# Splitting expert weights: who subtracts which piece, in which order, and where ScalarE decodes the rows

## The chip, the cores and the metric

The kernel runs on one core of one Trainium2 chip. The core has five engines that run side by side: TensorE (PE in the profile, with its weight loads as PEld), VectorE (DVE), ScalarE (ACT), GpSimd (POOL) and SyncE (SP), which only starts transfers. They share one on-chip memory in 128 partitions; TensorE writes its results to a second one (`ps`). Engines wait for each other by counters ("semaphores"). The metric is the device time of one execution in microseconds (us).

## The reference

The input is an image of 256 channels and 64x64 pixels, that is 4096 tokens of 256 numbers. Layer 0 is a group norm and an attention of 8 heads. Layer 1 works on tokens: a norm, an attention in which each token keeps its 32 best scores, and a mixture of experts in which each token goes to 2 of 8:

```python
gate_logits = xf @ Wg + bg
top_w, top_i = jax.lax.top_k(gate_logits, TOP_K)
top_w = jax.nn.softmax(top_w, axis=-1)
w_dense = jnp.sum(jax.nn.one_hot(top_i, E, dtype=xf.dtype) * top_w[..., None], axis=1)
out = jnp.zeros_like(xf)
for e in range(E):
    h = jax.nn.gelu(xf @ W1[e] + b1[e], approximate=False)
    out = out + w_dense[:, e:e + 1] * (h @ W2[e] + b2[e])
```

W1 of an expert is 256x1024 and W2 is 1024x256, both in float32.

## The kernel before

The program is a row of stages: group norm and projections, `attention_0` (to about 1460 us of the trace), projections, `attention_1` (1570 to 2510 us), `slot_tables`, and `experts` (2520 us to the end).

**The split in two parts.** TensorE multiplies float32 numbers here as a rounded part and the rest ("hi" and "lo"): each product is three matmuls, hi by hi, hi by lo and lo by hi (`in_parts`). The hi part is a copy in the rounded type, the lo part a subtraction of it from the original. For the weights of an expert ScalarE makes the hi part (`first_part`, L1699) and GpSimd or VectorE subtracts (L1599 or L1753). One expert's two matrices are cut into 8 pieces of 128x512: pieces 0 to 3 are W1, 4 to 7 are W2. `weight_part` gives the raw piece, its hi and its lo.

**Experts.** The tokens are sorted into 39 slots of 256 rows, each with one expert. `x_slots` in the chip's main memory holds for each row the normed token and four numbers more: the expert it chose first, two numbers from which its share follows, and its token number. For each slot, buffer `b` is the slot's number mod 2:

- SyncE loads weights, biases and rows for the slot after next once their buffers are free (`next_loads`).
- TensorE runs `up` (8 blocks of 6 matmuls, through a ring of 4 buffers `hidden`), then `turn` (transposes the next slot's rows, L1646), then `down` (two halves of 24 matmuls; the first half follows the blocks one by one).
- ScalarE applies GELU to each block (L1705) and makes the hi pieces in between.
- VectorE splits each block (`split_h`, L1745 and L1747), splits the next rows (`split_x`, L1736 and L1738), subtracts one weight piece (`second_part`, L1753), then waits for the slot's result, adds the bias (`copy_o`, L1774), decodes the rows' shares and token numbers (`decode`, L1759 to L1766: five small operations) and scales by the share (L1779, two operations of 128x256).
- GpSimd subtracts the other seven pieces: four of the next slot, then starts the two indirect transfers that add the scaled rows to `out` (`add_rows`, L1608), then three pieces of the slot after next.

The order on each engine is the order in which the code is written; nothing reorders it.

**Second attention.** 32 tiles of 128 tokens. For tile n TensorE multiplies weights by values (`values`, 8 chunks of 12 matmuls), transposes weight chunks (`turn`, L1119), and makes scores of tile n+2. VectorE finds each row's best 32 (`take_top`); a short test per row (L1318) says whether that was safe, and TensorE sums the failures over the 128 rows by a matmul (`count_fails`, L1110). VectorE reads the count (L1324), branches on it, masks the weights (`weigh`, L1351, four parts) and norms an earlier tile (`normalise`, L1379 to L1382), whose result TensorE transposes (`turn_norm`, L1126). GpSimd subtracts the lo parts of the weight chunks (L1026).

**The fill.** Early in `attention_0` SyncE fills `x_slots` with zeros in 26 transfers (L428), and it loads the heads from the third on only after they have landed.

## Time and profile before

| | us |
|---|---|
| median of 3 runs | 3305.13 (3303.26 to 3307.56) |
| the profiled execution's own time | 3305.91 |
| its span in the trace | 3304.1 |
| PE busy | 2874.8 (87%) |
| DVE busy | 2530.1 (77%) |
| ACT busy | 2108.3 (64%) |
| POOL busy | 987.7 (30%) |

The span is what the trace covers, and the time of the execution is 1.8 us longer. Busy time counts an instruction from its start to its end, also when it stands still in between: an operation that takes longer than its fellows of the same shape has waited inside. A clock of 1.00 is TensorE's full 2.4 GHz, 0.50 is 1.2 GHz.

### The profile page before, as it was taken

How to read it: one execution, taken by the hardware profiler on the slowest of the kernel's cores; microseconds unless marked ns; L12 is line 12 of the kernel's file. 1: busy time of each engine (PE TensorE's matmuls, PEld its weight loads, DVE VectorE, ACT ScalarE, POOL GpSimd, SP SyncE). 2: the span in 40 equal slices, each digit the busy share in tenths (PEclk: the TensorE clock that was granted, in tenths of full speed). 3: DMA queues.
4: the chain of work that ended last, by engine and by line, in shares of the span. 5: the costliest groups of instructions: out<-in, count | busy, mean ns of one | idle time of the engine just before them, and what ended most of it. 6: DMA issues, size and time to landing. Idle time of an engine off the chain costs nothing. (4 is left out here: it accounts for less than half of the span.)

```text
span 3304.1 us, 58037 instructions
## 1 busy us (share of the span) xinstructions
PE 2874.8 (87%) x18114; PEld 1754.1 (53%) x18114; DVE 2530.1 (77%) x5059; ACT 2108.3 (64%) x2910; POOL 987.7 (30%) x873
## 2 busy tenths in 40 slices
PE   6889999999999999888999999999994776677776
PEld 2412222222222222255888888888884776667766
DVE  7668888888888888657777777777764778888786
ACT  1289988999899998610677777777763333334333
POOL 2200000000000000000444444554444666556655
PEclk9999999999999999999999999999997888888888
DMA  2292100101010100130000000000012554455553
GB/s 106 66 377 112 26 14 15 26 1 27 2 26 1 26 1 1 42 124 12 12 25 21 25 23 23 23 25 25 25 47 98 138 135 134 134 138 139 149 141 83
DMA packets 137687, 212.16 MB, mean 64 GB/s; under 512 B 15744, under 2 KB 118528, under 8 KB 132096
## 3 DMA queue, kind: packets, MB, share of 16 engines
q1 hardware_dynamic: 122944, 190.32, 18.0%
q0 software_dynamic: 14528, 19.40, 3.5%
q8 instruction: 83, 1.36, 0.2%
q14 instruction: 132, 1.08, 0.1%
HBM read 133.49 MB, written 76.19 MB: 63 GB/s over the span
## 5 line engine op out<-in xcount | busy, mean ns | idle before, releaser
L487 ACT ACTIVATE big<-ps,big 128x1024 f32<-128x1024 f32 x1024 | 1068.1, 1127 | 112.6 <-PE ps L585 110.7
L585 PE MATMUL ps<-big 128*128 128x512 f16 x2048 | 557.2, 383 | 17.7 <-DMA big<-qk_scr 13.0
L598 PE MATMUL ps<-big 128*32 128x512 f32 x4096 | 545.3, 604 | 20.3 <-ACT big L475 20.3
L542 DVE TENSOR_TENSOR big<-big 128x1024 f32<-128x1024 f32 x320 | 393.0, 1228 | 192.0 <-ACT big L487 171.1
L585 PEld LDWEIGHTS ps<-big 128*128 128x128 f16 x2048 | 146.6, 97 | 654.7 <-ACT big L487 428.1
L1026 POOL TENSOR_TENSOR w_parts<-extra,w_parts 128x512 fp32r<-128x512 f32 x256 | 343.2, 1346 | 440.8 <-ACT w_parts L1216 437.8
L1599 POOL TENSOR_TENSOR e_parts<-big,e_parts 128x512 fp32r<-128x512 f32 x266 | 355.8, 1672 | 298.1 <-ACT e_parts L1699 298.1
L544 DVE TENSOR_TENSOR big<-big 128x1024 f32<-128x1024 f32 x320 | 397.0, 1241 | 11.0
L1636 PE MATMUL ps<-x_parts,e_parts 128*128 128x256 f32 x624 | 216.0, 346 | 216.4 <-DVE h_parts L1747 214.7
L1705 ACT ACTIVATE ps<-ps,big 128x256 f32<-128x256 f32 x312 | 139.2, 447 | 398.6 <-PE ps L1638 392.8
L451 POOL COPY big<-big 128x512 f32 (+1 forms) x16 | 9.9, 616 | 1202.7 <-DVE big L525 1202.7
L1081 PE MATMUL ps<-v_hi,w_parts 128*128 128x256 f32 x1024 | 303.7, 297 | 0.0
L1200 ACT ACTIVATE big<-ps 128x512 f32<-128x512 f32 x256 | 152.8, 597 | 232.1 <-PE ps L1083 224.2
L1083 PE MATMUL ps<-v_hi,w_parts 128*128 128x256 f32 x1024 | 290.7, 284 | 0.0
L1082 PE MATMUL ps<-v_lo,w_parts 128*128 128x256 f32 x1024 | 290.4, 284 | 0.0
L1304 DVE MAX8 extra<-big 128x8 f32<-128x128 f32 x1024 | 216.9, 279 | 78.8 <-ACT big L1200 76.7
L1636 PEld LDWEIGHTS ps<-x_parts,e_parts 128*128 128x128 f32 x624 | 153.0, 245 | 224.7 <-DVE h_parts L1747 222.4
L1081 PE MATMUL ps<-k_hi,q_parts 128*128 128x512 f32 x512 | 215.8, 422 | 10.7 <-POOL q_parts L1020 10.7
L1351 DVE SCALAR_TENSOR_TENSOR big<-big,extra 128x1024 f32<-128x1024 f32 x128 | 188.9, 1528 | 46.8 <-ACT big L1207 24.5
L1215 ACT ACTIVATE extra<-ps 128x512 f32<-128x512 f32 x256 | 153.0, 598 | 106.8 <-PE ps L1119 99.8
L1753 DVE TENSOR_TENSOR e_parts<-big,e_parts 128x512 fp32r<-128x512 f32 x38 | 159.9, 4209 | 72.9 <-ACT e_parts L1699 72.9
L1699 ACT ACTIVATE e_parts<-big 128x512 fp32r<-128x512 f32 x304 | 177.6, 621 | 54.5 <-DMA big<-w_in 54.4
(200 smaller groups left out, 6109.1 us busy)
## 6 DMA issues: line engine op xcount, KB each, us to landing
big<-w_in SPq DMA_DIRECT2D x78, 1024.0 KB, 7.3
x_slots<-big SPq DMA_DIRECT2D x26, 1360.0 KB, 35.5
big<-qk_scr SPq DMA_DIRECT2D x64, 256.0 KB, 6.5
big<-x_slots SPq DMA_DIRECT2D x39, 260.0 KB, 2.7
qk_scr<-big SPq DMA_DIRECT2D x64, 128.0 KB, 1.9
big<-b_in SPq DMA_DIRECT2D x39, 128.0 KB, 2.3
big<-x_in SPq DMA_DIRECT2D x8, 512.0 KB, 7.9
big<-xT_in SPq DMA_DIRECT2D x4, 1024.0 KB, 10.2
```

Source lines behind the costliest of these rows:

```text
L487: nc.scalar.activation(probs[:, g % RING_P, 2 * (u % 2):2 * (u % 2) + 2, :], ps[:, at:at + 2, :], ACT.Exp, bias=bound[hb]).then_inc(exp_do ...
L542: nc.vector.tensor_tensor(out=tmp[g % 2], in0=a, in1=b, op=ALU.add).then_inc(sum_done, 1)
L544: ch.link(nc.vector.tensor_tensor(out=acc, in0=acc, in1=tmp[g % 2], op=ALU.add))
L585: last = nc.tensor.matmul(ps[:, at + a, :], kst[hb][:, P * k:P * k + P], qst[hb][:, 2048 * half + 512 * (u // (2 * GROUPS)):][:, 0:512], s ...
L598: last = nc.tensor.matmul(ps[32 * j:32 * j + 32, PS_O, :], vh[hb][:, 4 * r + j, :], probs[:, g % RING_P, j, :], start=(r == 0), stop=(r == ...
L1026: nc.gpsimd.tensor_tensor(out=w_lo[c % RING_W], in0=wT[c % 2], in1=w_hi[c % RING_W].bitcast(F32), op=ALU.subtract).then_inc(lo_ready, 1)
L1081: nc.tensor.matmul(out, left_hi, right_hi, start=start, stop=False)
L1082: nc.tensor.matmul(out, left_hi, right_lo, start=False, stop=False)
L1083: return nc.tensor.matmul(out, left_lo, right_hi, start=False, stop=stop)
L1304: ins = nc.vector.max(pieces[:, 8 * g:8 * g + 8], score[:, PIECE * g:PIECE * g + PIECE])
L1599: nc.gpsimd.tensor_tensor(out=lo, in0=raw, in1=hi.bitcast(F32), op=ALU.subtract).then_inc(w_split, 1)
L1636: nc.tensor.matmul(out, left_hi, right_hi, start=start, stop=False)
```

## The change

In words:

- **Experts, weights.** GpSimd subtracts pieces 0 to 5 of the next slot in one row, and then starts the transfers of the slot before; VectorE subtracts pieces 6 and 7, as the last thing in its slot. ScalarE makes one hi piece behind each GELU. `down`, not `up`, waits for VectorE's pieces.
- **Experts, decoding.** The shares and token numbers are worked out by ScalarE behind the eight GELUs, in five small operations; GpSimd casts the token numbers just before its transfers. The rows of `x_slots` that belong to no token carry a dummy number from the fill, so that none has to be made later.
- **Experts, VectorE's order.** The result of slot s-1 is copied at the start of slot s, and its two scalings stand behind blocks 3 and 5 of `split_h`.
- **Experts, biases** have a semaphore each and are loaded at two times.
- **Second attention.** `count_fails` stands one chunk later, behind the last `turn` and the `values` behind it, and the row test is a `tensor_scalar` with two per-row numbers in place of a `scalar_tensor_tensor`.
- **Fill.** 34 transfers of 8 rows for each partition (each row a piece of 1040 bytes in main memory) in place of 26 of one piece of 10,880 bytes for each partition, from a block in which GpSimd writes the dummy numbers.
- `slot_tables` negates `owner` in one more small operation, and the constants for token numbers are shifted to match.

Core of the diff:

```diff
-    FILLS = 26
-    fill = SLOT_ROWS * ROW // P // FILLS
-    zeros = big[5][:, 5184:5184 + fill]
-    assert 5184 + fill <= 8192 and fill * FILLS * P == SLOT_ROWS * ROW
+    FILL = 4 * SQ
+    FILLS = SLOT_ROWS // P // FILL
+    blank = big[5][:, 5184:5184 + FILL * ROW].rearrange("p (r c) -> p r c", c=ROW)
+    assert 5184 + FILL * ROW <= 8192 and FILL * FILLS * P == SLOT_ROWS
...
-            sp.wait_ge(zeros_ready, 1)
+            sp.wait_ge(blank_ready, 2)
             for f in range(FILLS):
-                sp.dma_start(x_slots.rearrange("(p r) c -> p (r c)", p=P)[:, fill * f:fill * f + fill], zeros).then_inc(filled, 16)
-            sp.dma_start(out[S:S + SLOT, :].rearrange("(t p) c -> p t c", p=P),
-                         zeros[:, 0:SQ * C].rearrange("p (t c) -> p t c", c=C)).then_inc(filled, 16)
+                sp.dma_start(x_slots.rearrange("(r p) c -> p r c", p=P)[:, FILL * f:FILL * f + FILL, :], blank).then_inc(filled, 16)
+            sp.dma_start(out[S:S + SLOT, :].rearrange("(t p) c -> p t c", p=P), blank[:, 0:SQ, 0:C]).then_inc(filled, 16)
             sp.wait_ge(filled, 16 * FILLS + 16)
...
-            nc.gpsimd.memset(zeros, 0.0).then_inc(zeros_ready, 1)
+            nc.gpsimd.memset(blank, 0.0).then_inc(blank_ready, 1)
+            pool.wait_ge(blank_ready, 1)
+            nc.gpsimd.tensor_copy(blank.rearrange("p (r t) c -> p r t c", t=SQ)[:, :, :, R_TOK],
+                                  cst[:, C_DUMMY:C_DUMMY + SQ].unsqueeze(1).to_broadcast([P, FILL // SQ, SQ])).then_inc(blank_ready, 1)
...
                 for c in range(LAG, CH):
                     values(n, c - LAG)
-                    if c == CH - 1 and next_turns:
-                        if prev is not None and (not isinstance(prev, int) or prev > 0):
-                            pe.wait_ge(place_step, prev * PLACE_STEPS + (2 - PLACE_STEPS))
-                        count_fails(n + 1, 1 - b)
                     turn(n, b, c)
                 values(n, LAG)
+                if next_turns:
+                    if prev is not None and (not isinstance(prev, int) or prev > 0):
+                        pe.wait_ge(place_step, prev * PLACE_STEPS + (2 - PLACE_STEPS))
+                    count_fails(n + 1, 1 - b)
                 values(n, LAG + 1)
...
-                nc.vector.scalar_tensor_tensor(out=fail[b], in0=eighth, scalar=left, in1=top[b][:, TOPK - 1:TOPK],
-                                               op0=ALU.max, op1=ALU.is_ge).then_inc(fail_ready, 1)
+                nc.vector.tensor_scalar(fail[b], eighth, left, top[b][:, TOPK - 1:TOPK],
+                                        op0=ALU.max, op1=ALU.is_ge).then_inc(fail_ready, 1)
...
+            ch.step(nc.vector.tensor_scalar(owner[:, :], owner[:, :], -1.0, None, op0=ALU.mult))
...
-    DVE_PIECE = HALF - 1
-    POOL_W1, POOL_W2 = range(DVE_PIECE), range(HALF, PIECES)
-    POOL_PIECES = PIECES - 1
+    DVE_PIECES = 2
+    POOL_PIECES = PIECES - DVE_PIECES
+    DECODE_STEPS = 3
...
+    def by_pool(s, n):
+
+        return s * POOL_PIECES + (n + PIECES - POOL_PIECES)
...
+            def next_b2(s, b):
+                sp.wait_ge(o_copied, s + 1)
+                sp.sem_inc(sp_passed, 1)
+                load_b2(expert(bass.ds(s + 1, 1)), 1 - b)
 
             def next_loads(s, b):
 
-                sp.wait_ge(w_split, s * POOL_PIECES + HALF)
+                sp.wait_ge(w_split, by_pool(s, POOL_PIECES))
                 sp.sem_inc(sp_passed, 1)
-                sp.wait_ge(w_split_dve, s + 1)
+                sp.wait_ge(w_split_dve, s * DVE_PIECES + 1)
+                sp.sem_inc(sp_passed, 1)
                 e = expert(bass.ds(s + 2, 1))
                 load_w1(sp, e, b)
-                sp.wait_ge(w_split, s * POOL_PIECES + PIECES)
                 load_w2(sp, e, b)
+                next_b2(s, b)
+                sp.wait_ge(h_done, s * HC + HC)
+                sp.sem_inc(sp_passed, 1)
+                load_b1(expert(bass.ds(s + 2, 1)), b)
...
+                nc.gpsimd.tensor_copy(token, tokenf[b]).then_inc(token_ready, 1)
+                pool.wait_ge(token_ready, s + 3)
+                pool.sem_inc(pool_passed, 1)
                 for t in range(SQ):
-                    pool.indirect_dma_start(out=out, out_offset=bass.IndirectOffsetOnAxis(ap=token[b][:, t:t + 1], axis=0),
+                    pool.indirect_dma_start(out=out, out_offset=bass.IndirectOffsetOnAxis(ap=token[:, t:t + 1], axis=0),
...
-            second_parts(1, 1, POOL_W1)
-            second_parts(1, 1, POOL_W2)
-            second_parts(2, 0, POOL_W1)
-            second_parts(2, 0, POOL_W2)
+            second_parts(1, 1)
+            second_parts(2, 0)
             add_rows(0, 0)
-            second_parts(3, 1, POOL_W1)
-            with pool.Fori(0, PAIRS - 2) as r:
+            with pool.Fori(0, PAIRS - 1) as r:
                 for b in range(2):
-                    second_parts(r * 2 + (b + 3), 1 - b, POOL_W2)
+                    second_parts(r * 2 + (b + 3), 1 - b)
                     add_rows(r * 2 + (b + 1), 1 - b)
-                    second_parts(r * 2 + (b + 4), b, POOL_W1)
-            second_parts(NS - 2, 1, POOL_W2)
-            add_rows(NS - 4, 1)
-            second_parts(NS - 1, 0, POOL_W1)
-            second_parts(NS - 1, 0, POOL_W2)
-            add_rows(NS - 3, 0)
-            add_rows(NS - 2, 1)
-            add_rows(NS - 1, 0)
+            for s in (NS - 2, NS - 1):
+                add_rows(s, s % 2)
             pool.wait_ge(added, 16 * SQ * NS)
...
-                pe.wait_ge(w_split, s * POOL_PIECES + PIECES)
+                pe.wait_ge(w_split, by_pool(s, POOL_PIECES))
+                pe.wait_ge(w_split_dve, s * DVE_PIECES + 1)
...
+            def decode(s, at, b, loads):
+
+                act.wait_ge(x_loaded[b], 16 * loads)
+
+                act.wait_ge(token_ready, s + 1)
+                first, diff, second, tok = (xr[b][:, :, a] for a in (R_FIRST, R_DIFF, R_SECOND, R_TOK))
+                ch = Chain(act, decode_step, s * DECODE_STEPS)
+                ch.step(nc.scalar.activation(dist, first, ACT.Abs, bias=owner[:, at]))
+                ch.link(nc.scalar.activation(tokenf[b], tok, ACT.Copy))
+                ch.link(nc.scalar.activation(same, dist, ACT.Relu, bias=cst[:, C_ALL:C_ALL + 1], scale=-1.0))
+                for t in range(SQ):
+                    nc.scalar.activation(share[b][:, t:t + 1], same[:, t:t + 1], ACT.Identity, bias=second[:, t:t + 1],
+                                         scale=diff[:, t:t + 1]).then_inc(decoded, 1)
+
+            def slot(s, at, b, loads, next_loads):
                 for h in range(HC):
                     gelu(s, b, h, loads)
-                    if w2_next is not None and h % 2:
-                        first_part(s + 1, 1 - b, HALF + h // 2, w2_next)
-                if w1_next is not None:
-                    for n in range(HALF):
-                        first_part(s + 2, b, n, w1_next)
-
-            for h in range(HC):
-                gelu(0, 0, h, 1)
-                if h >= HALF:
-                    first_part(1, 1, h - HALF, 1)
-            for n in range(HALF, PIECES):
-                first_part(1, 1, n, 1)
-            for n in range(HALF):
-                first_part(2, 0, n, 2)
-            with act.Fori(0, PAIRS - 1) as r:
+                    if next_loads is not None:
+                        first_part(s + 1, 1 - b, h, next_loads)
+                decode(s, at, b, loads)
+
+            with act.Fori(0, PAIRS) as r:
                 for b in range(2):
-                    slot(r * 2 + (b + 1), 1 - b, r + (b + 1), r + 2, r + (b + 2))
-            slot(NS - 2, 1, PAIRS, PAIRS + 1)
-            slot(NS - 1, 0, PAIRS + 1)
+                    slot(r * 2 + b, bass.ds(r * 2 + b, 1), b, r + 1, r + (b + 1))
+            slot(NS - 1, slice(NS - 1, NS), 0, PAIRS + 1, None)
...
-            def split_h(s):
+            def split_h(s, between={}):
...
+                    if h in between:
+                        between[h]()
+
+            def second_parts(s, b):
+
+                for n in range(POOL_PIECES, PIECES):
+                    raw, hi, lo = weight_part(e_parts[b], n)
+                    dve.wait_ge(w_hi_ready, s * PIECES + (n + 1))
+                    nc.vector.tensor_tensor(out=lo, in0=raw, in1=hi.bitcast(F32), op=ALU.subtract).then_inc(w_split_dve, 1)
...
+            def copy_o(s, b, loads):
...
-                dve.wait_ge(b_loaded[b], 32 * loads)
+                dve.wait_ge(b2_loaded[b], 16 * loads)
                 nc.vector.tensor_tensor(out=yr[b], in0=ps[:, PS_O, :].rearrange("p (t c) -> p t c", c=C),
                                         in1=b2_t[b].unsqueeze(1).to_broadcast([P, SQ, C]), op=ALU.add).then_inc(o_copied, 1)
-                decode(s, at, b)
-                dve.wait_ge(o_copied, s + 2)
-                for t in range(SQ):
-                    nc.vector.tensor_scalar(yr[b][:, t, :], yr[b][:, t, :], share[b][:, t:t + 1], None, op0=ALU.mult).then_inc(o_scaled, 1)
-
-            DECODE_STEPS = 4
-            dve.sem_inc(added_seen, 1)
-            dve.sem_inc(w_split_dve, 1)
+
+            def scale_o(s, b, t):
+                if t == 0:
+                    dve.wait_ge(decoded, s * SQ + SQ)
+                    dve.wait_ge(o_copied, s + 2)
+                nc.vector.tensor_scalar(yr[b][:, t, :], yr[b][:, t, :], share[b][:, t:t + 1], None, op0=ALU.mult).then_inc(o_scaled, 1)
+
+            def slot(s, b, loads_before, more=True):
+                copy_o(s - 1, 1 - b, loads_before)
+                split_h(s, {3: lambda: scale_o(s - 1, 1 - b, 0), 5: lambda: scale_o(s - 1, 1 - b, 1)})
+                if more:
+                    split_x(s + 1)
+                    second_parts(s + 1, 1 - b)
```

How it moves instructions. First TensorE in the second attention, around the count (`ps<-extra,cst 128x1`); before:

```order
L1083 MATMUL ps<-v_hi,w_parts 128x256
L1149 ISA
L1110 MATMUL ps<-extra,cst 128x1 [waits a1_fail_ready,a1_place_step]
L1116 REGISTER_ALU
L1119 MATMUL ps<-cst,big 128x128 [waits a1_hi_ready]
L1119 MATMUL ps<-cst,big 128x128 x3
L1081 MATMUL ps<-v_hi,w_parts 128x256 [waits a1_lo_ready]
```

and now, in the same tile (the transposes are 12 matmuls further up):

```order
L1084 MATMUL ps<-v_lo,w_parts 128x256
L1085 MATMUL ps<-v_hi,w_parts 128x256
L1153 ISA
L1112 MATMUL ps<-extra,cst 128x1 [waits a1_fail_ready,a1_place_step]
L1083 MATMUL ps<-v_hi,w_parts 128x256 [waits a1_lo_ready]
L1084 MATMUL ps<-v_lo,w_parts 128x256
```

The count has moved behind four transposes and one chunk of 12 matmuls.

VectorE's end of a slot in the loop of the experts, before (`e_parts` is the weight piece, `big<-ps,big` the copy of the result, 128x2 the decoding, 128x256 the scalings):

```order
L1753 TENSOR_TENSOR e_parts_54<-big,e_parts_54 128x512 [waits ffn_w_hi_ready]
L1773 ISA [waits ffn_added_seen,ffn_o_ready]
L1774 TENSOR_TENSOR big<-ps,big 128x512 [waits ffn_b_loaded0]
L1759 ISA
L1759 SCALAR_TENSOR_TENSOR big<-big,owner 128x2
L1761 SCALAR_TENSOR_TENSOR big<-big,cst 128x2
L65 REGISTER_ALU
L1763 TENSOR_TENSOR big<-big 128x2 [waits ffn_decode_step]
L1764 SCALAR_TENSOR_TENSOR big<-big 128x2
L65 REGISTER_ALU
L1766 CAST big<-big 128x2 [waits ffn_decode_step]
L1779 TENSOR_SCALAR big<-big 128x256 [waits ffn_o_copied]
```

and now the middle of a slot (`h_parts` are the blocks):

```order
L1766 TENSOR_TENSOR h_parts<-ps,h_parts 128x256 [waits ffn_h_hi_ready]
L1789 ISA
L1791 TENSOR_SCALAR big<-big 128x256 [waits ffn_o_copied,ffn_decoded]
L1763 REGISTER_ALU
L1764 CAST h_parts<-ps 128x256 [waits ffn_h_done]
L1766 TENSOR_TENSOR h_parts<-ps,h_parts 128x256 [waits ffn_h_hi_ready]
L1763 REGISTER_ALU
L1764 CAST h_parts<-ps 128x256 [waits ffn_h_done]
L1766 TENSOR_TENSOR h_parts<-ps,h_parts 128x256 [waits ffn_h_hi_ready]
L1791 TENSOR_SCALAR big<-big 128x256
```

The scalings now stand among the blocks of the next slot, with no decoding; the weight pieces follow behind `split_x`.

GpSimd in the loop, before:

```order
L1599 TENSOR_TENSOR e_parts_55<-big,e_parts_55 128x512 [waits ffn_w_hi_ready]
L1603 ISA
L1605 REGISTER_ALU [waits ffn_o_scaled]
L1608 DMA out<-big 4352x256 [waits ffn_added]
L1608 DMA out<-big 4352x256
L1598 ISA
L1599 TENSOR_TENSOR e_parts_54<-big,e_parts_54 128x512 [waits ffn_w_hi_ready]
L1598 REGISTER_ALU
```

and now:

```order
L1620 TENSOR_TENSOR e_parts_55<-big,e_parts_55 128x512 [waits ffn_w_hi_ready]
L1624 ISA
L1626 REGISTER_ALU [waits ffn_o_scaled]
L1628 CAST big<-big 128x2 [waits ffn_added]
L1629 REGISTER_ALU
L1632 DMA out<-big 4352x256 [waits ffn_token_ready]
L1632 DMA out<-big 4352x256
L1619 ISA
L1620 TENSOR_TENSOR e_parts_54<-big,e_parts_54 128x512 [waits ffn_w_hi_ready]
```

Before, the transfers stood in the middle of a row of pieces; now they stand between one slot's six pieces and the next slot's.

## Rows read from the trace of the kernel before

**Rows 1.** Busy time, experts stage: PE, PEld, DVE, ACT, POOL, clock, DMA, GB/s.
```profile
2620.00:3304.00 684.00, 479.12 (x3415) 472.08 (x3413) 543.28 (x923) 261.56 (x536) 403.94 (x303) 0.84 0.49 132
```

**Rows 2.** Waits, whole span: waiter, releaser, total us, times, longest.
```profile
PE ps L1636 <- DVE h_parts L1747: 214.7, 38, 6.5
...
PE ps L1110 <- DVE extra L1318: 41.6, 32, 7.6
```

**Rows 3.** Groups by line in the experts stage, DVE.
```profile
L1753 DVE TENSOR_TENSOR e_parts<-big,e_parts 128x512 fp32r<-128x512 f32 x33 | 155.0, 4698 | 67.9 <-ACT e_parts L1699 67.9
...
L1759 DVE SCALAR_TENSOR_TENSOR big<-big,owner 128x2 f32<-128x2 f32 x33 | 78.5, 2378 | 0.0
```

**Rows 4.** Timeline of one expert slot, DVE and POOL: start, us, work.
```profile
2900.04 7.93 DVE L1753 TENSOR_TENSOR e_parts<-big,e_parts 128x512 fp32r<-128x512 f32 x1 [2.09 <-ACT e_parts L1699]
...
2899.63 1.56 POOL L1608 DMA_INDIRECT out<-big  x1 [0.30 <-issue]
...
2900.64 6.78 POOL L1599 TENSOR_TENSOR e_parts<-big,e_parts 128x512 fp32r<-128x512 f32 x5
```

**Rows 5.** Timeline of PE, first and last of 38 turns of an input.
```profile
2538.75 0.60 PE L1646 MATMUL ps<-cst,big 128*128 128x128 f32 x4
...
3273.34 0.60 PE L1646 MATMUL ps<-cst,big 128*128 128x128 f32 x4
```

**Rows 6.** Busy time: after a slot's wait, and the last slot.
```profile
2890.00:2894.20 4.20, 3.97 (x18) 3.97 (x19) 3.68 (x11) 1.44 (x3) 0.00 (x0) 0.50 0.48 108
...
3279.50:3291.50 12.00, 12.00 (x98) 11.70 (x96) 7.85 (x24) 3.58 (x8) 3.11 (x2) 1.00 0.30 33
```

**Rows 7.** Timeline of the experts' first slots, POOL and DVE.
```profile
2538.91 14.72 POOL L1599 TENSOR_TENSOR e_parts<-big,e_parts 128x512 fp32r<-128x512 f32 x11
...
2549.81 2.70 DVE L1779 TENSOR_SCALAR big<-big 128x256 f32<-128x256 f32 x2
```

**Rows 8.** Timeline of ACT in slot 0, and ACT and DVE in the last slot.
```profile
2536.58 0.45 ACT L1705 ACTIVATE ps<-ps,big 128x256 f32<-128x256 f32 x1 [0.89 <-PE ps L1638]
...
2537.48 0.44 ACT L1705 ACTIVATE ps<-ps,big 128x256 f32<-128x256 f32 x1
...
3280.51 0.45 ACT L1705 ACTIVATE ps<-ps,big 128x256 f32<-128x256 f32 x1 [5.97 <-PE ps L1638]
...
3287.49 0.42 DVE L1747 TENSOR_TENSOR h_parts<-ps,h_parts 128x256 fp32r<-128x256 f32 x1
```

**Rows 9.** Timeline of one tile of the second attention: PE, DVE, POOL.
```profile
2108.19 0.28 PE L1083 MATMUL ps<-v_hi,w_parts 128*128 128x256 f32 x1
...
2109.70 0.35 PE L1110 MATMUL ps<-extra,cst 128*128 128x1 f32 x2 [1.23 <-DVE extra L1318]
...
2111.81 0.28 PE L1081 MATMUL ps<-v_hi,w_parts 128*128 128x256 f32 x1
...
2118.79 0.38 PE L1126 MATMUL ps<-cst,row 128*128 128x128 f32 x2
...
2108.42 1.13 DVE L1318 SCALAR_TENSOR_TENSOR extra<-extra 128x1 f32<-128x1 f32 x1
...
2110.09 0.16 DVE L1324 CAST extra<-ps 128x1 int32<-128x1 f32 x1 [0.54 <-PE ps L1110]
...
2111.86 2.31 DVE L1351 SCALAR_TENSOR_TENSOR big<-big,extra 128x1024 f32<-128x1024 f32 x1 [1.61 <-issue]
...
2117.91 0.41 DVE L1381 TENSOR_SCALAR row<-extra,gate 128x256 f32<-128x256 f32 x1
...
2111.80 1.29 POOL L1026 TENSOR_TENSOR w_parts<-extra,w_parts 128x512 fp32r<-128x512 f32 x1 [0.91 <-ACT w_parts L1216]
```

**Rows 10.** Timeline of SP's fill of x_slots, its next load, and DMA behind it.
```profile
170.01 70.91 SPq L428 DMA_DIRECT2D x_slots<-big  x26
...
339.67 0.37 SPq L421 DMA_DIRECT2D big<-qk_scr  x1
...
260.00:280.00 20.00, 19.70 (x128) 4.10 (x126) 16.87 (x18) 16.97 (x18) 0.61 (x1) 1.00 0.48 200
```

95 lines of the change are left out of this document (38 added, 57 removed).

## The prediction

> **What bounds the kernel now.** I read the views in this order: busy time by stage, waits, groups by line, then timelines of single slots and tiles. The reader is to see in the first that the experts stage, where most of the change lies, has no full engine: in 684 us PE is busy for 479, DVE for 543, ACT for 262, POOL for 404, at a mean clock of 0.84 [rows 1]. So it is bound by a chain. The waits name it: PE stood 214.7 us, 38 times, for VectorE's `split_h` [rows 2]. VectorE is late because of two operations that stand still inside: the weight piece L1753 takes 4698 ns on average and the first decoding operation L1759, on 128x2 numbers, 2378 ns; together (155.0 + 78.5) / 33 = 7.1 us per slot [rows 3]. The timeline shows where that time is: L1753 begins at 2900.04 and ends at 2907.97, while GpSimd subtracts five pieces from 2900.64 to 2907.42 [rows 4]. VectorE, with two inputs in the shared memory, got in only after the whole row of five. TensorE's first turn in this stage is at 2538.75 and its last at 3273.34, 37 slots apart: 734.6 / 37 = 19.85 us per slot [rows 5]. After the stand TensorE also runs at clock 0.50 for 4.2 us [rows 6].
>
> The last slot tells what a slot costs without GpSimd's pieces and without the stand: 12.0 us, PE busy throughout, clock 1.00 [rows 6].
>
> **The slot after the change, step by step.** Time 0 is the start of `up` at full clock; the last slot's is 3279.5 [rows 6].
> 1. The first GELU starts at 3280.51, so at 1.0 [rows 8]. ACT now makes one hi piece behind each GELU. In slot 0 it did just that, and two GELUs are 37.48 - 36.58 = 0.9 us apart [rows 8]. So the GELUs start at 1.0 + 0.9h, the eighth at 7.2, and the hi pieces are ready from 2.0 on.
> 2. VectorE splits a block within 0.8 us of the GELU's end (two operations of 0.42 with little between, [rows 8] has one). Blocks 0 to 3 are done at 1.0 + 2.7 + 0.45 + 0.8 = 4.9.
> 3. GpSimd's six pieces start at 2.05. One takes 1.29 us where it runs alone [rows 9], so the borders between them lie at 3.3, 4.6, 5.9, 7.2, 8.5, 9.8.
> 4. The scaling of the last result, behind block 3, meets this run at 4.9. In the first slots GpSimd's run of eleven pieces began after an idle time, as it will now, and VectorE got in between pieces: two scalings took 2.70 us, 1.35 each, one border each [rows 7]. So this one waits to 5.9 and ends at 6.1; blocks 4 and 5 are split by 7.7; the second scaling meets the border that the first moved, 8.7, and ends at 8.8; blocks 6 and 7 are split by 10.4.
> 5. From the end of the last split to the end of `down` the last slot needed 3.5: its last split ends at 3287.49 + 0.42, and PE is busy to within 0.1 of 3291.5 [rows 6, 8]. Slot: 10.4 + 3.5 = 13.9 us.
>
> What lies beside this. `split_x` and VectorE's two pieces (0.7 us each when free, of which [rows 3] shows only the mean) run from 10.4 to 13.2, after GpSimd's run, beside its two transfers and ahead of the next copy. Each of those takes 1.56 us with 0.30 ahead of it [rows 4]; GpSimd is through at 2.05 + 7.8 + 0.4 (cast, VectorE's turns) + 3.7 = 14.0, and its next piece comes at 13.9 + 2.05 = 16.0. ACT's five decoding operations, bounded by 0.2 and by 0.45 us each (a whole GELU, [rows 8]), end by 10.5 at the latest, and ACT is free until 14.9. Nothing on ACT stands behind them but the next GELU. The `down` waits for VectorE's pieces of a slot before, done at 13.2 of that slot. The loads of w1 and w2 for the slot after next are issued after VectorE's second piece, at about 14.7, and needed at 2.0 of the slot after the next: 15 us later. The stage moves 132 GB/s at a share of 0.49 [rows 1], so 269 GB/s at full share, and a slot's 19.85 us x 132 = 2.6 MB need 9.7 us of it: hidden. If that cover went, a slot would still not be under 9.7.
>
> Sum: (19.85 - 13.9) x 37 = 220 us less. Bounds: with no wait at either scaling the last split ends at 8.9 and the slot is 12.4: 276 less; with the scaling held through the run (rival A) 16.7: 117 less. I take 13.9, since [rows 7] is a run that starts in the same way.
>
> A rule of the Trainium skill bears on step 4. The page SBUF — State Buffer, section Who interferes with whom, says that the port pair that VectorE shares with GpSimd is locked for the whole of one instruction and the second to issue blocks until the first has finished. By it VectorE would never wait for more than one piece, which is my 13.9; [rows 7] agrees (1.35 us), [rows 4] does not: 7.9 us across five. Its price for step 4 would be the same whichever way GpSimd's run begins.
>
> Another page of the Trainium skill, Perfetto Trace Analysis, section GPSIMD Engine Instruction, advises to take GpSimd's time from start to start, not from the reported span. Here eleven pieces in 14.72 us are 1.34 each with VectorE's turns in them [rows 7], near the 1.29 that I use.
>
> **The second attention.** In the tile shown PE is done with a chunk at 2108.19 + 0.12, and its count waits to 2109.70, since VectorE's row test, one number per row, took 1.13 us [rows 9]; such waits add up to 41.6 us in 32 tiles [rows 2]. Now PE goes on with a `turn` and a chunk (2111.81 - 2109.70, less 0.2 for the count itself: 1.9) and counts at 2110.2, with the test long done. That takes 1.4 us of standing away, but VectorE reads the count 0.5 us later than before. Then: it needs 2111.86 - 2110.09 = 1.77 us to branch, which brings its first masking to 2112.3; there GpSimd's piece from 2111.80 to 2113.1 holds it, as it held it before (2.31 us), and the masking ends where it ended. So `normalise` still ends at 2117.91 + 0.41 = 2118.3. TensorE comes to `turn_norm` (2118.79 before) 1.4 us earlier, at 2117.4, and waits there for VectorE to 2118.4. The gain is 0.4 us a tile where 1.4 was removed, and in tiles where nothing covered the 0.5, less. I take 0.33 x 30 = 10 us; bounds 0 and 1.37 x 30 = 41.
>
> **The rest.** The fill's last issue ends at 241, and the transfers behind it are over by about 270, since the window from 260 holds 0.48 of full share; the next load of a head is at 339.67 [rows 10]. With rows of 1040 bytes the 34,816 x 1040 bytes = 36 MB at the 269 GB/s of the experts stage need 135 us, from 170 to 305: hidden with 35 us to spare. One more operation in `slot_tables`: 0.2 us. At the end the final decoding (0.6 us) leaves VectorE and a cast comes on GpSimd: 0. Slot 0 gives its hi pieces earlier on ACT: 0 to 1 us. These cancel to 0.
>
> Total: 3305.9 - 220 - 10 = 3076 by the profiled execution, whose own time is 0.8 above the median: 3075 us.
>
> **The rivals.**
> A. *VectorE is held through the whole run.* Were GpSimd's run to behave as in [rows 4], the scaling at 4.9 would end at about 10.0; then blocks 4 and 5, the second scaling, blocks 6 and 7 (3.5 us) to 13.2, and the slot is 16.7. For it: all the stands of 7 and 8 us. Against: each of these runs began in the shadow of a transfer started by GpSimd (2899.63 + 1.56 reaches past 2900.64), and the new run starts two us after the transfers. 3305 - 3.15 x 37 - 10 = 3178.
> B. *The whole wait in the second attention comes back.* If VectorE's masking starts in time, 41 instead of 10: 3044. Against: the path through `turn_norm` above.
> C. *TensorE's clock, and slower than before.* The new slot has several short waits of up to 1.3 us instead of one long one. If these sufficed to keep the clock at 0.50, 96 matmuls at the 3.97 / 18 = 0.22 us of [rows 6] and the turn are 21.6 us a slot: 1.75 x 37 = 65 slower, 3360 with the 10 taken off. It decides from a slot of 20.3 us on. Against: the 1.23 us wait of [rows 9] is followed by matmuls of 0.28, the length of full clock.
>
> **How the numbers follow.** Forecast 0.68, A 0.17, B 0.10, C 0.05. The forecast's own range is 3019 (12.4 us a slot) to 3100. The range for 8 in 10 reaches from 3012 to 3180, up to A's price and partly to B's with shorter slots. Within 0.2% (6.6 us, about what a measurement of this kernel can tell from no change) lies only a slot between 19.9 and 20.3: 0.01, taken from C. Slower is the rest of C: 0.04. Faster 0.95.
>
> **What the profile will show.** Right: turns of TensorE 13 to 14.5 us apart; a clock of 0.95 or more in the stage; scalings of 0.35 to 1.4 us; weight pieces on VectorE of 0.7; the wait at the count gone and a wait of about 1 us at `turn_norm` for `normalise`; no wait for weights. Wrong: a scaling of 4 us or more (A); tiles shorter by 1.3 us (B); the clock at 0.50 (C); PE waiting for weights, or the third head's load later than 340.

## The result: 3058 us, and the profile after

| | before | after |
|---|---|---|
| median, us | 3305.08 | 3058.18 (3055.59 to 3060.49, 4 runs) |
| ratio, 95% interval | | 0.9252 (0.9236 to 0.9268) |
| profiled execution, its span | 3305.91, 3304.1 | 3058.74, 3056.9 |
| PE, DVE, ACT, POOL busy | 2874.8, 2530.1, 2108.3, 987.7 | 2815.3, 2325.8, 2149.9, 930.8 |

3075 was predicted, inside a range of 3012 to 3180; the time came out 17 us lower.

The experts stage by busy time, the columns of [rows 1]:

```profile
2540.00:3020.00 480.00, 445.48 (x3561) 430.80 (x3560) 412.37 (x819) 321.45 (x764) 389.03 (x321) 1.00 0.73 202
```

TensorE is busy for 93% of it instead of 70%, at clock 1.00 instead of 0.84. Its turns, second and last of the stage, to be read with [rows 5]:

```profile
2527.34 0.49 PE L1661 MATMUL ps<-cst,big 128*128 128x128 f32 x2
...
3024.38 0.49 PE L1661 MATMUL ps<-cst,big 128*128 128x128 f32 x3
```

They are 37 slots apart: 497.04 / 37 = 13.43 us per slot, where it was 19.85. (There are 39 turns in the stage; the 2538.75 of [rows 5] is the second as well, not the first, so that the 37 slots of the prediction are the same ones.) The groups by line that answer to [rows 3], VectorE's scaling and weight pieces:

```profile
L1791 DVE TENSOR_SCALAR big<-big 128x256 f32<-128x256 f32 x71 | 76.3, 1074 | 0.0
L1776 DVE TENSOR_TENSOR e_parts<-big,e_parts 128x512 fp32r<-128x512 f32 x72 | 46.2, 683 | 0.0
```

A scaling takes 0.34 us where it is alone (two in the last slot), so 1.07 means that it waited about 0.7 us, one border; the weight pieces wait for nothing. The timeline of one slot (start, duration), which begins with the first `up` matmul at 2762.62 and ends with the next slot's at 2776.09:

```profile
2763.54 0.45 ACT L1719 ACTIVATE ps<-ps,big 128x256 f32<-128x256 f32 x1 [3.68 <-PE ps L1653]
...
2767.48 1.09 DVE L1791 TENSOR_SCALAR big<-big 128x256 f32<-128x256 f32 x1
...
2770.07 1.05 DVE L1791 TENSOR_SCALAR big<-big 128x256 f32<-128x256 f32 x1
...
2772.28 0.42 DVE L1766 TENSOR_TENSOR h_parts<-ps,h_parts 128x256 fp32r<-128x256 f32 x1
...
2773.95 1.28 DVE L1776 TENSOR_TENSOR e_parts<-big,e_parts 128x512 fp32r<-128x512 f32 x2
...
2764.62 7.62 POOL L1620 TENSOR_TENSOR e_parts<-big,e_parts 128x512 fp32r<-128x512 f32 x6 [1.43 <-ACT e_parts L1713]
...
2773.18 1.55 POOL L1632 DMA_INDIRECT out<-big  x1 [0.80 <-POOL big L1628]
2775.04 1.61 POOL L1632 DMA_INDIRECT out<-big  x1 [0.31 <-issue]
2778.09 7.63 POOL L1620 TENSOR_TENSOR e_parts<-big,e_parts 128x512 fp32r<-128x512 f32 x6 [1.44 <-ACT e_parts L1713]
```

GpSimd's run of six starts 1.4 us after the last transfer was issued, and both scalings get in at a border of it. From its issue such a transfer needs 3.9 us in the median until it has landed, so it is still under way when the run starts.

The second attention, waits of TensorE (total us, times, longest), which answer to [rows 2], and the groups of the row test and the masking in 1700 to 2500 us:

```profile
PE ps L1128 <- DVE row L1383: 26.9, 31, 4.8
...
PE ps L1112 <- DVE extra L1320: 7.6, 1, 7.6
```

```profile
L1353 DVE SCALAR_TENSOR_TENSOR big<-big,extra 128x1024 f32<-128x1024 f32 x108 | 148.5, 1426 | 39.2 <-issue 39.2
...
L1320 DVE TENSOR_SCALAR extra<-extra 128x1 f32<-128x1 f32 x27 | 7.4, 273 | 1.0
```

The wait at the count is gone but for the first of 7.6 us (41.6 before), and at `turn_norm` there are now 26.9 us, where the kernel before had 6.1 in two waits. The masking that follows the count in one tile:

```profile
2102.42 1.29 POOL L1028 TENSOR_TENSOR w_parts<-extra,w_parts 128x512 fp32r<-128x512 f32 x1 [0.72 <-ACT w_parts L1218]
...
2103.07 1.72 DVE L1353 SCALAR_TENSOR_TENSOR big<-big,extra 128x1024 f32<-128x1024 f32 x1 [1.61 <-issue]
```

It is held by GpSimd's piece as in the tile of [rows 9], but for a shorter time (1.72 us, there 2.31), since the piece started 0.65 us ahead of it. Of the 32 tiles before, 13 had the first masking held and 18 the second (2.3 us either way), and it took as long in both: from the first masking's start to the end of `normalise`'s 128x256 operation were 6.46 us in the median before, and 5.89 now. From count to count a tile takes 28.21 us, before 28.69 (means of 26 tiles).

**Where the 247.2 us of span went.** 37 slots: -237.6. The first turn of the experts comes 15.2 us earlier (2526.91 before, 2511.68 now): the second attention, with a us or two of chance in it (2511.7 to 2514.1 in seven traces that are alike up to there). From the first turn to the second +3.8 (11.84, now 15.66; but 13.58 in `e3`, which has the same slot 0), and behind the last +1.8 (30.76, now 32.5).

### The profile page after: what moved, and what is told of

It reads as the page before. It is cut to its first block and busy times, and to the rows that moved or that the text cites. A ratio compares the mean times of both kernels' runs of the same rounds, so it can differ in the third digit from the quotient of the medians.

```text
span 3056.9 us, 58736 instructions
## 1 busy us (share of the span) xinstructions
PE 2815.3 (92%) x18114; PEld 1687.2 (55%) x18114; DVE 2325.8 (76%) x4903; ACT 2149.9 (70%) x3123; POOL 930.8 (30%) x875
## 5 line engine op out<-in xcount | busy, mean ns | idle before, releaser
L1028 POOL TENSOR_TENSOR w_parts<-extra,w_parts 128x512 fp32r<-128x512 f32 x256 | 328.7, 1289 | 441.8 <-ACT w_parts L1218 439.0
L1620 POOL TENSOR_TENSOR e_parts<-big,e_parts 128x512 fp32r<-128x512 f32 x228 | 289.6, 1302 | 84.0 <-ACT e_parts L1713 84.0
L1083 PE MATMUL ps<-k_hi,q_parts 128*128 128x512 f32 x512 | 216.1, 422 | 10.6 <-POOL q_parts L1022 10.6
L1651 PE MATMUL ps<-e_parts,h_parts 128*128 128x256 f32 x624 | 187.1, 300 | 35.5 <-DVE h_parts L1766 35.5
L600 PEld LDWEIGHTS ps<-big 128*32 128x32 f32 x4096 | 81.2, 107 | 241.7 <-ACT big L489 133.6
L1353 DVE SCALAR_TENSOR_TENSOR big<-big,extra 128x1024 f32<-128x1024 f32 x128 | 175.5, 1423 | 46.6 <-issue 46.6
L1085 PE MATMUL ps<-k_hi,q_parts 128*128 128x512 f32 x512 | 202.1, 395 | 0.0
L1084 PE MATMUL ps<-k_lo,q_parts 128*128 128x512 f32 x512 | 202.0, 394 | 0.0
```

The costliest lines, as they stand in the source:

```text
L600: last = nc.tensor.matmul(ps[32 * j:32 * j + 32, PS_O, :], vh[hb][:, 4 * r + j, :], probs[:, g % RING_P, j, :], start=(r == 0), stop=(r == ...
L1028: nc.gpsimd.tensor_tensor(out=w_lo[c % RING_W], in0=wT[c % 2], in1=w_hi[c % RING_W].bitcast(F32), op=ALU.subtract).then_inc(lo_ready, 1)
L1083: nc.tensor.matmul(out, left_hi, right_hi, start=start, stop=False)
L1084: nc.tensor.matmul(out, left_hi, right_lo, start=False, stop=False)
L1085: return nc.tensor.matmul(out, left_lo, right_hi, start=False, stop=stop)
L1620: nc.gpsimd.tensor_tensor(out=lo, in0=raw, in1=hi.bitcast(F32), op=ALU.subtract).then_inc(w_split, 1)
```

## The experiments

All are edits of the changed kernel, but for two of the kernel before. The kernel before took 3304 to 3310 us (medians) on the same chips.

**1 to 4. The second attention apart from the experts.** The count at its old place, with the old row test (`e1`) or the new one (`e2`); the new place with the old test (`e3`); and a third place with the new test (`e4`), between the last `turn` and the chunk behind it:

```diff
                     turn(n, b, c)
+                if next_turns:
+                    ...
+                    count_fails(n + 1, 1 - b)
                 values(n, LAG)
-                if next_turns:
-                    ...
-                    count_fails(n + 1, 1 - b)
                 values(n, LAG + 1)
```

> The changed kernel with the second attention as it was before (old place of the count, old row test). Theory (the attention gained only what the path through turn_norm allows, 0.5 us a tile): tiles 28.7 us apart instead of 28.2, whole time 3058 + 15 = 3073 us, expert slots still 13.5 us. Rival (the attention's edit gives nothing and its 15 us come from somewhere else, such as the fill): 3058 us and tiles of 28.2.

> The changed kernel with the count in its old place, ahead of the last turn, but with the new row test of 0.27 us. Theory (with the count behind a turn and a chunk, VectorE gets it too late and TensorE then waits at turn_norm): TensorE waits about 0.35 us at the count and not at turn_norm, tiles of 28.72 - 0.87 = 27.85 us, 3058 - 0.35 x 30 = 3048 us, so faster than with the count moved. Rival (the move is what gives the gain, the test's length does not matter): tiles of 28.7 us, 3073 us.

> The changed kernel with the count one chunk on, but the old row test (1.1 us). Theory (the test is done 1.5 us before TensorE comes to the count there, so its length is covered): tiles of 28.2 us, 3058 us. Rival (the shorter test is what counts): tiles of about 28.7 to 29 us, 3075 to 3080 us.

> The changed kernel with the count between the last turn and the chunk behind it, and the new test. Theory: TensorE comes there 0.4 us later than in the old place, when the test is just done, so it waits at neither place: tiles of 27.5 us, 3058 - 0.7 x 30 = 3037 us. Rival (VectorE's own work bounds the tile once nothing is waited for at the count): tiles of 28.2 us, 3058 us.

| count | row test | tile, us | time, us |
|---|---|---|---|
| old place | old | 28.69 | 3071.23 (3068.99 to 3073.39, 4 runs) |
| old place | new | 27.90 | 3047.27 (3045.72 to 3047.74, 4 runs) |
| new place | old | 28.21 | 3057.45 (1 run) |
| new place | new (the change) | 28.21 | 3058.18 |
| between | new | 27.50 | 3038.24 (3036.32 to 3040.71, 4 runs) |

All four tiles and times came out as the theories said. So all but the second attention, and that is the experts above all, makes 234 of the 247 us. Of the two edits in the attention the test alone would have given 24 us, more than both together: at the new place the test is done in time whichever way it is written, and the later count costs on the other side. TensorE's waits with the count in between:

```profile
PE ps L1112 <- DVE extra L1320: 7.6, 1, 7.6
...
PE ps L1128 <- DVE row L1383: 5.1, 2, 3.9
```

Neither the wait at the count nor the one at `turn_norm` is left: a move of the count must stay within the slack on both sides, and one chunk (1.4 us) was too much.

**5 and 6. What the one border per scaling costs.** In `e5` ScalarE makes both scalings (the edit is a loop of two `activation`s with `share` as their scale, behind the last GELU and ahead of `decode`), and in `e6` they stay on VectorE, behind block 7, where GpSimd's run is nearly over:

```diff
-                split_h(s, {3: lambda: scale_o(s - 1, 1 - b, 0), 5: lambda: scale_o(s - 1, 1 - b, 1)})
+                split_h(s, {7: lambda: [scale_o(s - 1, 1 - b, t) for t in range(SQ)]})
```

> The changed kernel with the two scalings of a slot's result on ScalarE, behind its eighth hi piece and ahead of the decoding, instead of on VectorE between the blocks. Theory (what is left above TensorE's 12 us in a slot of 13.47 are the waits of the scalings for GpSimd's pieces, 1.09 and 1.05 us where one takes 0.34 alone): slots of 12.2 to 12.5 us, 3058 - 1.1 x 37 = 3017 us. Rival (ScalarE's pace of 0.88 us a block, or the transfers, bound the slot): 13.4 us, 3055 us.

> The changed kernel with both scalings on VectorE behind the eighth block, ahead of split_x. Theory (the waits do not matter where TensorE is not waiting for the blocks behind them): the last block is split at 8.9 us of the slot, the scalings wait for a border there, VectorE is through at 13.0: slots of 12.4 to 13.0 us, 3020 to 3040 us. Rival (VectorE's total work with its waits bounds the slot): 13.5 us, 3058 us.

Measured: 3014.25 us (3012.80 to 3015.16, 4 runs), slot 12.29 us; and 3027.63 us (3027.37 to 3029.85, 4 runs), slot 12.62 us. Both theories had the time. The stage with ScalarE scaling:

```profile
2540.00:2980.00 440.00, 439.32 (x3579) 433.49 (x3578) 422.65 (x751) 329.56 (x824) 399.36 (x321) 1.00 0.77 221
```

TensorE is busy for 99.8% of it: the slot is at the floor that TensorE sets. The two borders were worth 1.14 us a slot, 42 us in all, and they were all that kept TensorE waiting.

In `e6` the scalings did not wait for one border, as its theory had it. One slot of it, and GpSimd's pieces (group by line) there and in the changed kernel:

```profile
2768.97 2.68 DVE L1791 TENSOR_SCALAR big<-big 128x256 f32<-128x256 f32 x2
...
2762.13 1.55 POOL L1632 DMA_INDIRECT out<-big  x1 [0.31 <-issue]
2763.14 8.10 POOL L1620 TENSOR_TENSOR e_parts<-big,e_parts 128x512 fp32r<-128x512 f32 x6
```

```profile
L1620 POOL TENSOR_TENSOR e_parts<-big,e_parts 128x512 fp32r<-128x512 f32 x209 | 282.4, 1850 | 0.0
```

```profile
L1620 POOL TENSOR_TENSOR e_parts<-big,e_parts 128x512 fp32r<-128x512 f32 x213 | 270.8, 1303 | 49.5 <-ACT e_parts L1713 49.5
```

The slot is shorter here, so the run begins 0.5 us before the issue of the last transfer is over (2762.13 + 1.55), as in [rows 4], and the first scaling stands 2.42 us, until the run has ended; behind block 7 this costs TensorE little. The pieces tell such a run: each lasts 1.85 us although the next begins 1.25 us after it, so that each is still open for 0.6 us when the next begins. In the changed kernel they last 1.30 us at the same distance. The kernel with ScalarE scaling has runs with the early start too (1.85 us), but there VectorE has nothing in them that they could hold up.

**7. The kernel before, with GpSimd's transfers behind its run.** This is the order of the change, without its other parts:

```diff
                     second_parts(r * 2 + (b + 3), 1 - b, POOL_W2)
-                    add_rows(r * 2 + (b + 1), 1 - b)
                     second_parts(r * 2 + (b + 4), b, POOL_W1)
+                    add_rows(r * 2 + (b + 1), 1 - b)
```

> The kernel before with one edit: GpSimd starts a slot's transfers behind the three pieces of W1, not ahead of them. Theory (a run of GpSimd that does not begin in the shadow of its transfer lets VectorE in at each border, but VectorE then has six small operations in a row that each wait for one border, so the order alone does not help much): no VectorE operation above 2 us, slots of 18 to 20 us, 3240 to 3305 us. Rival (the shadow is what cost the 7 us a slot): slots of 13 to 14 us, 3080 us.

Measured: 3184.59 us (1 run), slot 16.59 us. The time fell between what the theories gave, a miss for both. VectorE's piece (group by line) and ScalarE's waits:

```profile
L1753 DVE TENSOR_TENSOR e_parts<-big,e_parts 128x512 fp32r<-128x512 f32 x34 | 53.1, 1563 | 144.2 <-ACT e_parts L1699 144.2
```

```profile
ACT e_parts L1699 <- DMA big<-w_in: 127.4, 32, 5.2
```

The long stands are gone: 1563 ns where [rows 3] has 4698, and none of 38 above 1.81 us. They are gone since VectorE's operations now meet another run: the one behind the transfers still begins before their issue is over (in one slot at 2817.03, with the issue lasting to 2817.58), but VectorE's piece and its decoding come in the next one, which begins after an idle time. But a second limit stood behind them: ScalarE now waits 4.0 us a slot for the weights to land. The order alone gives 121 us; the other half of the gain is that pieces and loads were dealt out anew.

**8. Slot 0.** The first slots' biases loaded ahead of slot 1's weights:

```diff
+            load_b1(slice(0, 1), 0)
+            load_b2(slice(0, 1), 0)
             load_w1(sp, e, 1)
             load_w2(sp, e, 1)
-            load_b1(slice(0, 1), 0)
-            load_b2(slice(0, 1), 0)
```

> The changed kernel with slot 0's biases loaded ahead of slot 1's weights. Theory (slot 0 lasted 15.7 instead of 11.8 us since ScalarE waited until 2519.3 for biases queued behind two weight transfers): the first GELU about 4 us earlier, 3054 us, slots in the loop unchanged at 13.47. Rival (the weights' transfer then comes late by as much): 3058 us.

Measured: 3055.20 us (1 run); from the first turn to the second 11.18 us instead of 15.66. In the changed kernel ScalarE started late there:

```profile
2519.34 1.28 ACT L1719 ACT_TABLE_LOAD   x1 [30.39 <-DMA big<-b_in]
```

The biases stood in the queue behind 2 MB of weights. The time agrees, though one run can't tell 3 us. But the wait for them is not what the change had added to slot 0. The kernel before, ScalarE and SyncE:

```profile
2531.46 1.28 ACT L1705 ACT_TABLE_LOAD   x1 [27.31 <-PE ps L1638]
2534.15 1.54 ACT L1705 ACTIVATE ps<-ps,big 128x256 f32<-128x256 f32 x4 [1.41 <-DMA big<-b_in]
...
2526.41 0.57 SPq L1561 DMA_DIRECT2D big<-b_in  x1
```

There too SyncE issued the biases behind the two weight transfers (2525.45 and 2525.95). What differs comes after. Before, ScalarE had loaded its table (1.28 us) while it waited, and its first GELU began 7.24 us behind the first turn; now it loads the table once the biases have landed, and the GELU begins 8.95 us behind. And from there to the second turn are 6.7 us instead of 4.6: the first four GELUs ran in one row of 1.54 us, where now each has a hi piece behind it, 0.88 us apart, and TensorE was granted a clock of 0.50 from 2524 to 2526. The first part is 1.7 us and the second 2.1. The edit here shortens only the first: the GELU begins 4.4 us behind the turn, and from there it is 6.8 us.

**9. The three improvements together**, of experiments 4, 5 and 8.

> The changed kernel with the three improvements together: the count between the last turn and its chunk, the row scalings on ScalarE ahead of the field reads, and slot 0's biases ahead of slot 1's weights. Theory: the three lie in different stretches, so their gains add: 3058 - 20 (count) - 44 (scalings) - 3 (biases) = 2991 us, 2986 to 2997; tile of the second attention 27.5 us, slot 12.3 to 12.4 us with TensorE busy over 99%. Rival: with the slot bound by TensorE the gains of the count and the biases are partly waits that move elsewhere; then 3000 to 3014, and a stretch shows TensorE waiting that did not before.

Measured: 2991.72 us (2990.08 to 2992.25, 5 runs), ratio 0.905 (0.9037 to 0.9062) to the kernel before and 66 us under the change. Tile 27.50 us, slot 12.30 us; TensorE in the stage:

```profile
2530.00:2970.00 440.00, 439.30 (x3575) 433.29 (x3574) 424.53 (x750) 326.84 (x818) 398.84 (x320) 1.00 0.76 217
```

The gains add to within 1 us, as they lie in different stretches.

**10. When is VectorE held through a whole run?** The changed kernel with 24 trials behind its end:

```python
pool_op(0)
if kind != "idle":
    pool.indirect_dma_start(...)
if kind == "gap":
    pool.wait_ge(probe_added, 16 * done)
for n in range(1, 6):
    pool_op(n)
```

VectorE's one operation is released by `pool_op(0)`, with a cast of 0.42 us ahead of it (kind "during"), or by `pool_op(1)` (the other kinds).

> The changed kernel, and behind its last transfer 24 trials that compute nothing of the result (they overwrite weight pieces no longer used and add to the spare rows of the output). In each trial GpSimd subtracts one piece, then (all but the kind 'idle') issues one scattered transfer, then subtracts five pieces in a row; VectorE does one operation, either the two-input subtraction of 128x512 (0.69 us alone) or the scaling of 128x256 (0.34 us alone). Kinds: 'idle' = no transfer, VectorE's operation arrives during GpSimd's second piece; 'during' = it arrives while GpSimd issues the transfer; 'behind' = it arrives in the first piece of the five that directly follow the transfer (released by the first of them, so in the second); 'gap' = the same, but the five start only after the transfer has landed. Theory: what matters is that VectorE's operation arrives while GpSimd issues its transfer and the run follows at once: 'during' 6.5 to 9 us for both operations, the three others 0.7 to 2.1 us (one border). Rival 1: a run begun in the shadow of a transfer is closed as a whole: 'behind' is held to the run's end as well, 4.5 to 6 us, 'idle' and 'gap' are not. Rival 2: it needs what else went on in the slots of the kernel before: then all four kinds show 0.7 to 2.1 us.

The timeline, one trial of each kind with the two-input subtraction (L1845), in the order idle, during, behind, gap; in the first row the run of six has no transfer in it:

```profile
3056.45 1.74 DVE L1845 TENSOR_TENSOR e_parts<-big,e_parts 128x512 fp32r<-128x512 f32 x1 [10.04 <-POOL e_parts L1652]
...
3063.54 0.68 DVE L1845 TENSOR_TENSOR e_parts<-big,e_parts 128x512 fp32r<-128x512 f32 x1
3075.55 5.38 DVE L1845 TENSOR_TENSOR e_parts<-big,e_parts 128x512 fp32r<-128x512 f32 x1 [11.33 <-POOL e_parts L1652]
3087.68 1.74 DVE L1845 TENSOR_TENSOR e_parts<-big,e_parts 128x512 fp32r<-128x512 f32 x1 [6.75 <-POOL e_parts L1652]
...
3053.94 7.80 POOL L1652 TENSOR_TENSOR e_parts<-big,e_parts 128x512 fp32r<-128x512 f32 x6
...
3063.32 1.55 POOL L1661 DMA_INDIRECT out<-big  x1 [0.15 <-issue]
3064.35 6.67 POOL L1652 TENSOR_TENSOR e_parts<-big,e_parts 128x512 fp32r<-128x512 f32 x5
...
3072.67 1.55 POOL L1661 DMA_INDIRECT out<-big  x1 [0.15 <-issue]
3073.70 6.67 POOL L1652 TENSOR_TENSOR e_parts<-big,e_parts 128x512 fp32r<-128x512 f32 x5
...
3082.53 1.55 POOL L1661 DMA_INDIRECT out<-big  x1 [0.15 <-issue]
3086.39 6.58 POOL L1652 TENSOR_TENSOR e_parts<-big,e_parts 128x512 fp32r<-128x512 f32 x5 [2.31 <-DMA out<-big]
```

All three repeats of a kind agree to 0.01 us, and the scaling of 128x256 does the same: 1.33, 0.34, 4.98, 1.34 us. "Behind" is held until the run is over (it ends at 3075.55 + 5.38 = 3080.93, the run at 3073.70 + 6.67 = 3080.37). My theory fell and rival 1 holds: what decides is that the run starts while the transfer ahead of it is still being issued (3072.67 + 1.55 lies past 3073.70). An operation that arrives during the issue passes at once, if it is through before the run begins. So does the stand of [rows 4] read: VectorE's piece arrived at 2900.04 and needs 0.69, to 2900.73; the run began at 2900.64. In that trace this tells all slots but the first two, whose run is another: 17 of VectorE's 36 pieces would be through before the run begins and took 0.7 us, and the 19 others took 7.1 to 8.0. A transfer that is only under way doesn't do it: in the changed kernel the second one is, at the start of each run of the loop.

**11. The changed kernel with the transfers ahead of its six pieces.**

```diff
-                    second_parts(r * 2 + (b + 3), 1 - b)
                     add_rows(r * 2 + (b + 1), 1 - b)
+                    second_parts(r * 2 + (b + 3), 1 - b)
```

> The changed kernel with GpSimd's transfers put back ahead of its six pieces, nothing else. In both cases GpSimd starts its pieces about 6.5 (second scaling) + 3.7 (transfers) us behind the slot's first block and the slot grows. Theory: VectorE's own two pieces arrive while the transfers are issued and are held to the end of the run of six: a VectorE piece shows up to 6 to 9 us instead of 0.68, the splits of the next slot come late, slot 18 to 20 us, time 3230 to 3300 us. Rival (order costs only the later start of the pieces, VectorE gets in at a border as elsewhere): VectorE's pieces at most 2.1 us, slot 15.5 to 16.5 us, 3130 to 3170 us.

Measured: 3253.61 us (1 run), slot 18.4 us. The time is in my theory's range, its mechanism isn't there. The timeline of one slot, and TensorE's waits:

```profile
2805.79 1.28 DVE L1776 TENSOR_TENSOR e_parts<-big,e_parts 128x512 fp32r<-128x512 f32 x2
2808.61 0.69 DVE L1784 TENSOR_TENSOR big<-ps,big 128x512 f32<-128x512 f32 x1 [1.54 <-PE ps L1653]
...
2804.20 1.55 POOL L1632 DMA_INDIRECT out<-big  x1 [0.80 <-POOL big L1628]
2806.06 1.84 POOL L1632 DMA_INDIRECT out<-big  x1 [0.30 <-issue]
2807.35 7.93 POOL L1620 TENSOR_TENSOR e_parts<-big,e_parts 128x512 fp32r<-128x512 f32 x6
```

```profile
PE ps L1651 <- POOL e_parts L1620: 137.4, 30, 4.9
```

VectorE's pieces ended at 2807.07, before the run, and were not held. The slot grew because TensorE waits 4.6 us for GpSimd's fourth piece; from that piece to the end of the second scaling are 8.6 us, not the 6.5 that I had put. And the copy L1784, which takes one of its inputs from `ps`, took 0.69 us in the middle of a run with the early start. In the kernel before, the operation right behind such a copy shows that the run was closed:

```profile
2802.64 0.69 DVE L1774 TENSOR_TENSOR big<-ps,big 128x512 f32<-128x512 f32 x1 [1.10 <-PE ps L1638]
2803.25 5.24 DVE L1759 SCALAR_TENSOR_TENSOR big<-big,owner 128x2 f32<-128x2 f32 x1
...
2801.66 6.80 POOL L1599 TENSOR_TENSOR e_parts<-big,e_parts 128x512 fp32r<-128x512 f32 x5
```

**12. The kernel before, with only a gap.** GpSimd waits for its transfers to land before it goes on, and nothing changes place:

```diff
+                pool.wait_ge(added, s * (16 * SQ) + 16 * SQ)
```

> The kernel before with one wait added and no order changed: GpSimd goes on to its run of subtractions only when its two transfers have landed (the trials behind the changed kernel showed about 2.3 us for that). Theory now: a run of GpSimd that begins while its own transfer is still being issued closes the shared path as a whole, and a run that begins from rest does not. Then VectorE's subtraction (L1753, 7.9 us and 8.0 us in two slots looked at) takes 0.7 or at most 2.1 us in every slot, although GpSimd does the same work in the same order and later, and the slot falls from 19.85 us to 15 to 17 us, where the load of the weights ends the wait as in the kernel before with the transfers behind the pieces (16.6 us a slot, ScalarE 4.0 us a slot on w_in): 3305 - 37 x 3.9 = 3160 us, 3090 to 3210. Rival: the hold comes from the length of the run or from its place beside VectorE's operation; then L1753 still shows 5 to 8 us in most slots, and the added wait of 2.3 us makes the kernel 0 to 85 us slower (3305 to 3390).

Measured: 3162.89 us (3161.24 to 3164.54, 2 runs), ratio 0.9558 (0.953 to 0.9586), slot 15.88 us. VectorE's piece, GpSimd in one slot, and ScalarE's wait:

```profile
L1754 DVE TENSOR_TENSOR e_parts<-big,e_parts 128x512 fp32r<-128x512 f32 x29 | 36.1, 1245 | 126.1 <-ACT e_parts L1700 126.1
```

```profile
2896.46 1.55 POOL L1608 DMA_INDIRECT out<-big  x1 [0.30 <-issue]
2901.60 9.22 POOL L1599 TENSOR_TENSOR e_parts<-big,e_parts 128x512 fp32r<-128x512 f32 x7 [3.58 <-DMA out<-big]
```

```profile
ACT e_parts L1700 <- DMA big<-w_in: 124.6, 31, 5.6
```

GpSimd now idles 3.6 us there and runs seven pieces in a row instead of five, and the kernel is 142 us faster for it: none of 38 pieces of VectorE took over 1.82 us, where 19 had taken over 7. The first decoding operation takes at most 0.66 us here, where it had taken up to 5.7. The length of the run is not what holds; its start is. Beyond that the load of the weights bounds, as in experiment 7.

## Why the prediction was right, and where it was off

- **What bounded the kernel** (VectorE's stands, 7.1 us a slot): confirmed by experiment 12, which removes only the early start of the run. But the stands alone are worth only 4.0 us a slot, not 7.1, since the wait for weights comes next. The forecast didn't rest on that difference, as it was built up from the last slot and not by taking the stand off.
- **Step 1, GELUs** at 1.0 + 0.9h: measured 0.92 and 0.88 apart.
- **Step 2, splits of blocks 0 to 3 done** at 4.9: first scaling at 4.86.
- **Step 3, GpSimd's run** from 2.05, 1.29 each: from 2.00, 1.27 each.
- **Step 4, the scalings** 1.2 and 1.1 us, last split at 10.4: 1.09 and 1.05, 10.08. This was the step on which most hung, and the rule from [rows 7] held. The reason given against rival A, that the stands began in the shadow of a transfer, is now shown by experiments 10 and 12. The margin was smaller than "two us": the run began 1.4 us behind the issue, and once a slot is about 1 us shorter (experiments 5 and 6) it begins 0.5 us before its end again. So the lower bound of 12.4 us a slot, with both scalings among the blocks and no wait, can't be had in this order: at such a pace they would meet a closed run.
- **Step 5, the rest of `down`** 3.5: 3.39. Slot 13.9: 13.47 in this slot and 13.43 in the mean. So the term of 220 us was mis-sized by 17.6 (measured 237.6): 0.32 us a slot too much up to the last split, 0.11 behind it and 0.04 from this slot to the mean, times 37. The 0.32 came together from a first GELU and pitches of blocks and pieces that were each 0.02 to 0.08 too long.
- **The clock** (rival C): 1.00 in the whole stretch from 2540 to 3020 us. A wait of 0.80 and one of 0.17 us a slot don't lower it, the 6 us of before did. **Weights**: no wait for them, as worked out.
- **The second attention**, 10 us: 14.4 from 30 tiles by 0.48, 15.2 with all. The step that was off is "the masking ends where it ended". That took GpSimd's piece to start 0.5 us ahead of the masking; in the tile shown it started 0.65 ahead, so the masking ends 0.15 us sooner, and 0.33 + 0.15 = 0.48. That the last digit agrees is luck, as the 0.33 was the 0.4 of one tile less an allowance that no row gave. Rival B's 41 us were not had, and could not be: 7.6 of them are the first wait, which stayed. Some 21 us went to the wait at `turn_norm`, forecast as such at 1 us a tile (0.7).
- **The rest**, put at 0: the fill was hidden, as predicted (TensorE is busy for 1110.75 us of 300 to 1460, before 1110.45; the next load of a head is at 340.76, past the 340 named as a sign of the opposite, but all of it lies 1 us later from the fill's first issue on, at 171.06 instead of 170.01). The step that missed is slot 0, "0 to 1 us" less: it came out 3.8 us longer. The hi pieces do come earlier, but each now stands ahead of a GELU (2.1 us, with some of TensorE's low clock in it), and the table load has moved behind the wait for the biases (1.7 us) [experiment 8]. I had counted what the pieces gain and not what the GELUs lose. The tail took 1.8 more: from the last turn to the last slot's first GELU are 8.6 us instead of 7.2, and with the scalings on ScalarE 7.2 again, so 1.5 of it are the scalings' waits once more.

By terms: 17.6 and 5.2 us too little gain, and 5.6 us too little loss, 17.2 together; the forecast missed by 16.8.

## What to carry to other kernels

Look at how a run of GpSimd's operations begins, not only at how long it is. If it starts while GpSimd's own transfer is still being issued, VectorE's two-input operations and scalings in the shared memory were shut out to the run's end; in the profile such a run shows by pieces that overlap each other; a wait for the transfer (experiment 12), or an order in which those operations meet another run (experiment 7), costs little and can give back much. When a stand is taken off the critical path, build the new period up from all engines, loads included: here 3.1 of the 7.1 us went to the next limit until pieces and loads were placed anew. And before a wait is dodged by a later place, see whether the work behind it can be made cheaper where it stands: the row test in another form gave 24 us, the move with it 13.
